# Sums of squares over channels in a gated state-space mixer: transposes and row sums in place of products with ones

## The edit

`SUM_BANK` and the products with ones go. TensorE transposes each 128x128 block of `ssum` instead, four of a half into each of the two gate banks, so that tokens lie on partitions. VectorE then sums each row of 128 with a reduction along the free axis, one reduction a half, and scales the sums in place. The second half's transposes wait for one more gate step, the first two gate products of the next group wait for `mean_square`, and a new semaphore `rows` orders the scaling behind the reductions.

```diff
@@ mixer_phase
         TG_BANK, Y_BANK, O_BANK = (m.bank[3], m.bank[2]), m.bank[4:6], m.bank[6:8]
-        SUM_BANK = TG_BANK[0]
@@ vector: mean_square
-                dve.wait_ge(s["ss"], 1 + 2 * g + 2)
-                dve.wait_ge(s["outsb"], 1 + TT * g + TT)
-                nc.vector.tensor_scalar(rms[:, :], SUM_BANK[:, 0:TT], 1.0 / (XT * P), RMS_EPS,
+                for hf in range(2):
+                    dve.wait_ge(s["ss"], 1 + 2 * g + hf + 1)
+                    if hf == 0:
+                        dve.wait_ge(s["outsb"], 1 + TT * g + TT)
+                    nc.vector.tensor_reduce(rms[:, 4 * hf:4 * hf + 4],
+                                            TG_BANK[hf][:, :].rearrange("p (t c) -> p t c", t=4), AX.X,
+                                            ALU.add).then_inc(s["rows"], 1)
+                dve.wait_ge(s["rows"], 1 + 2 * g + 2)
+                nc.vector.tensor_scalar(rms[:, :], rms[:, :], 1.0 / (XT * P), RMS_EPS,
                                         ALU.mult, ALU.add).then_inc(s["ms"], 1)
@@ tensor: project_gate
-                if st == 0:
+                if st < 2:
                     pe.wait_ge(s["ms"], 1 + g)
@@ tensor
-            def sum_over_channels(g, hf):
+            def turn_sums(g, hf):
                 pe.wait_ge(s["ssum"], 1 + SUMS * g + SUMS - 1 + hf)
-                pe.wait_ge(s["sg"], 1 + STEPS * g + STEPS - 1)
+                pe.wait_ge(s["sg"], 1 + STEPS * g + STEPS - 1 + hf)
                 for t in range(4):
-                    last = nc.tensor.matmul(SUM_BANK[:, 4 * hf + t:4 * hf + t + 1], ssum[:, hf, t * P:(t + 1) * P],
-                                            m.ones[:, :], start=True, stop=True)
+                    last = nc.tensor.transpose(TG_BANK[hf][:, t * P:(t + 1) * P], ssum[:, hf, t * P:(t + 1) * P],
+                                               m.ident[:, :])
                 last.then_inc(s["ss"], 1)
```

More of the change, by code:

```diff
@@ L883, in __init__ @@
             "tap", "conv", "mix", "xd", "sg", "ysb", "cbt", "gsum", "outsb", "ms", "inv", "wolo",
-            "yg", "ylo", "ssum", "wlo", "masked0", "masked1", "base_in", "a_in", "lb_in"])
+            "yg", "ylo", "ssum", "wlo", "masked0", "masked1", "rows", "base_in", "a_in", "lb_in"])
         self.raw_in = [ctx.enter_context(nc.semaphore(f"mx_raw_in{i}")) for i in range(3)]
@@ L1509, in _ @@
             start_at_one(dve, [s["turned"], s["mix"], s["sg"], s["ysb"],
-                               s["ms"], s["inv"], s["wolo"]])
+                               s["ms"], s["inv"], s["wolo"], s["rows"]])
             start_after_quad(dve, [s["gsum"], s["outsb"]])
@@ L1790, in tail @@
                     ip.project(pe, g + 1, 5)
-                    sum_over_channels(g, 0)
-                    sum_over_channels(g, 1)
+                    turn_sums(g, 0)
+                    turn_sums(g, 1)
                     b_dot_c(g + 1, 1)
```

## What the kernel has to compute

```python
proj = hidden_states @ in_proj_w.T
gate, xBC, dt = jnp.split(proj, [INTER, INTER + CONV_DIM], axis=-1)
xBC = silu(causal_conv4(xBC) + conv_b)
x, Bm, Cm = jnp.split(xBC, ...)
y = _ssd(x, Bm, Cm, D, dt, dt_bias)          # chunks of 128 tokens
yg = y * jax.nn.silu(gate)
yg_g = yg.reshape(Bsz, S, NG, GROUP)          # 8 groups of 1024 channels
rstd = jax.lax.rsqrt(jnp.mean(jnp.square(yg_g), axis=-1, keepdims=True) + EPS)
out = (yg_g * rstd).reshape(Bsz, S, INTER) * norm_w
return out @ out_proj_w.T
```

## The kernel as it stood

| | |
|---|---|
| time, median of 3 runs | 1529.77 us (1527.75 to 1530.61) |
| the profiled execution's own time | 1528.7 us |
| its span | 1526.9 us |
| mean granted TensorE clock | 0.991 |
| TensorE busy | 1484.1 us, 97% of the span |
| VectorE busy | 1291.0 us, 85% |
| GpSimd busy | 1151.8 us, 75% |
| ScalarE busy | 1017.4 us, 67% |
| line 1763, products with ones | 128 matmul records, median 250 ns, each with a weight load of 192 ns |
| line 1567, `mean_square` | 8 times, 156 ns |

### Its profile

One profiled execution on the slowest core, in us unless ns is written; L12 is line 12 of the kernel. 1 busy time (PEld: TensorE's weight loads), 2 busy tenths in 40 slices (PEclk: granted clock), 3 DMA queues, 4 the chain that ended last, 5 costly groups with the idle time before them and its releaser, 6 DMA issues. The chain is left out here.

```text
span 1526.9 us, 24483 instructions
## 1 busy us (share of the span) xinstructions
PE 1484.1 (97%) x7784; PEld 1219.2 (80%) x7784; DVE 1291.0 (85%) x1648; ACT 1017.4 (67%) x2154; POOL 1151.8 (75%) x917
## 2 busy tenths in 40 slices
PE   6979899999999999999999999999999999999998
PEld 4767788888888888888888888888888888888776
DVE  6689987998789987998789887998799988998675
ACT  4466777667766777667776777667776777667540
POOL 3016997699958997699858997699859997699830
PEclk9989999999999999999999999999999999999999
DMA  3026552544434442544434442544434442544201
GB/s 126 1 89 191 178 158 84 166 152 152 133 111 152 152 153 77 168 150 152 135 112 153 149 151 77 175 148 151 142 110 150 150 150 78 172 151 143 94 15 56
DMA packets 165680, 198.79 MB, mean 130 GB/s; under 512 B 21040, under 2 KB 86576, under 8 KB 165296
## 3 DMA queue, kind: packets, MB, share of 16 engines
q1 hardware_dynamic: 165552, 197.22, 39.6%
HBM read 160.98 MB, written 36.18 MB: 129 GB/s over the span
## 5 line engine op out<-in xcount | busy, mean ns | idle before, releaser
L166 PE MATMUL bank<-h_hi,mx_w_hi 128*128 128x512 f32 x1152 | 458.6, 398 | 4.7 <-POOL mx_w_lo L920 3.8
L167 PE MATMUL bank<-h_lo,mx_w_hi 128*128 128x512 f32 x1152 | 449.9, 391 | 0.0
L168 PE MATMUL bank<-h_hi,mx_w_lo 128*128 128x512 f32 x1152 | 449.1, 390 | 0.0
L976 DVE SCALAR_TENSOR_TENSOR mx_acc<-bank,mx_cw,mx_acc 128x510 f32<-128x510 f32 (+2 forms) x480 | 354.9, 745 | 44.8 <-ACT mx_acc L961 30.6
L1541 DVE TENSOR_TENSOR mx_mix<-mx_mix,mx_cbt 128x1536 f32<-128x1536 f32 x128 | 272.6, 2135 | 34.9 <-ACT mx_mix L1359 34.9
L1349 ACT ACTIVATE mx_mix<-mx_csb,ncs 128x256 f32<-128x256 f32 x512 | 217.9, 498 | 120.8 <-PE bank L1736 117.6
L166 PEld LDWEIGHTS bank<-h_hi,mx_w_hi 128*128 128x128 f32 x1152 | 217.0, 188 | 56.2 <-POOL mx_w_lo L920 4.1
L1233 POOL TENSOR_TENSOR mx_y<-mx_y,mx_sg 128x512 f32<-128x512 f32 x128 | 248.5, 1962 | 13.1 <-DVE mx_y L1549 13.0
L168 PEld LDWEIGHTS bank<-h_hi,mx_w_lo 128*128 128x128 f32 x1152 | 216.9, 188 | 46.0
L920 POOL TENSOR_TENSOR mx_w_lo<-mx_w_raw,mx_w_hi 128x512 fp32r<-128x512 f32 x144 | 187.6, 1304 | 85.5 <-ACT mx_w_hi L915 85.0
L167 PEld LDWEIGHTS bank<-h_lo,mx_w_hi 128*128 128x128 f32 x1152 | 217.2, 189 | 42.2
(11 more groups left out here) (171 smaller groups left out, 2245.5 us busy)
## 6 DMA issues: line engine op xcount, KB each, us to landing
mx_csb<-cs_rows SPq DMA_DIRECT2D x128, 512.0 KB, 4.1
mx_w_raw<-in_w_in SPq DMA_DIRECT2D x144, 256.0 KB, 3.9
x_squares<-mx_th SPq DMA_DIRECT2D x128, 256.0 KB, 2.0
mx_xd<-x_squares SPq DMA_DIRECT2D x512, 64.0 KB, 2.0
mx_wo_raw<-in_w_out SPq DMA_DIRECT2D x64, 256.0 KB, 4.2
res<-in_x SPq DMA_DIRECT2D x8, 256.0 KB, 4.7
out<-res SPq DMA_DIRECT2D x8, 256.0 KB, 2.0
f_base_raw<-in_base_wt SPq DMA_DIRECT2D x1, 1024.0 KB, 7.7
```

Of the source, the lines that this page charges most:

```text
L166: nc.tensor.matmul(out, w_hi, x_hi, start=first, stop=False)
L167: nc.tensor.matmul(out, w_hi, x_lo, start=False, stop=False)
L168: return nc.tensor.matmul(out, w_lo, x_hi, start=False, stop=last)
L976: self.nc.vector.scalar_tensor_tensor(dst, src[:, :, 0:SEQ - k], self.cw[:, c, TAPS - 1 - k:TAPS - k], dst, ALU.mult, ALU.add).then_inc(s[ ...
```

## Timing with the edit

New time over old: 0.9964, so close to no change.

The changed kernel takes 1524.19 us (median of 13 runs, 1520.0 to 1526.76) beside 1529.12 us of the kernel before (13 runs, 1527.65 to 1531.02). The ratio is 0.9964, with an interval of 0.9957 to 0.9971: 5.5 us faster, 4.4 to 6.6. The profiled execution took 1522.31 us with a span of 1520.5 us and a mean granted clock of 0.991, as before.

A forecast was written before the change was run, and what follows sets the result against it. TensorE was taken to bound the kernel; eight groups saving 0.59 us each gave 4.7 us, lowered to 4.2 us for a slower burst, with VectorE's reductions absorbed. That gave 1525.6 us, range 1523.8 to 1528.8.

The forecast's parts named there:

- TensorE bounds the kernel at the sums: At the sums TensorE, busy for 97% of the span, runs without a gap while VectorE and the others wait for it.
- The saving per group: Eight transposes replace 16 ones passes of 1.71 us: 0.59 us saved a group, or 0.35 to 0.5 by a slower burst.
- Two reductions of 0.68 us: VectorE's two 128x512 reductions out of PSUM take about 1.4 us a group, replacing a 0.16 us operation; gate products unaffected.
- VectorE catches up within a pair: VectorE's 68.8 us of waits for token products absorb the delay; the mix is read beyond 450 us, so TensorE never waits.
- The strongest way to a slower kernel: Transposed x, stored and reloaded, reaches token products late: 8 x (1.4 - 0.59) adds 6.5 us, 1536.3 us; slower had chance 0.08.
- The last group is worth nothing either way: In the last group the root comes about 0.5 us later, TensorE 0.6 us earlier; VectorE's small gaps take that up.
- The number: Whole kernel: 1525.6 us, range 1523.8 to 1528.8; chance 0.70 of being faster by over 0.2%.

## Looking back

### Why the time fell by 5.5 us, and where the prediction missed

The main cause of the measured outcome: TensorE, busy for 97% of the span, makes the sums over channels in 8 passes of 0.109 us in place of 16 passes of 0.107 us on average, and its next product ends 0.91 us sooner in each of 8 groups, 7.3 us in all. About 2 us of this are missing in the timed runs, and what the runs point to is a weight remainder that GpSimd finishes late. Two runs bound both halves. With the products with ones kept but made in one pass each, and no reduction at all, the kernel took 1521.98 us, 7.5 us below before. With the transposes and reductions, and GpSimd making the remainder before it masks the decay rows, it took 1521.64 us, 8.0 us below.

- **TensorE bounds the kernel at the sums, and the saving is worth its full size there.** Right. The step at each sum is still there at the end of the trace.
- **The saving per group, forecast at 0.35 to 0.59 us and taken as 0.525.** Too small, and this is the term of the sum that failed: it is 0.91 us. The price of eight transposes was read from two bursts in the tail, as 1.12 us in one and 1.36 us in the other. The 1.36 us is the length of the records from the first start to the last end, and both bursts have it; it takes in the last record, which overlaps the next product, and cannot be set against the 1.71 us between starts. From first to last start both take 1.09 us. And both have a pause in them, as four transposes wait for each tile of the normalised input: 0.32 us from the fourth to the fifth. The first burst, and one without a wait in the same trace of before, a few rows on:

```profile
1469.29 1.36 PE L146 MATMUL bank<-ident,mx_csb 128*128 128x128 f32 x8
...
1478.36 1.04 PE L146 MATMUL bank<-ident,f_xn 128*128 128x128 f32 x8
```

  Less the 0.27 us of the last one the second is 0.77 us for seven distances, 0.11 us each, and 0.87 us for eight, as the changed kernel shows. The Trainium skill ("TensorE: Matmul & The Clock Gate", section "LDWEIGHTS (loading the stationary operand)") gives a weight load as its columns divided by 1.2, in ns, 107 ns for 128 columns. The distances here are close to it, 0.109 us with 128 columns moving and 0.112 us with one, though the records of the loads themselves last 0.14 and 0.19 us; that the load sets the distance is inferred and not shown by a run. The other 0.08 us, the next product being shorter behind transposes, could be suspected from the trace of before: there it lasts 0.68 us behind the sums, and the same kind of product just after lasts 0.60.

```profile
438.04 0.60 PE L1701 MATMUL bank<-mx_acc 128*128 128x256 f32 x2
```

- **Two reductions of 0.68 us, forecast from an operation of the same size.** Right in price: 682 ns mean, 1.28 us for the pair. The gate products that wait for their result were not held up.
- **VectorE catches up within a pair, and TensorE does not notice.** This step failed too. The forecast looked at what reads the mix, beyond 450 us, and took that for the only consumer. Yet the same delay holds x's store, and by the order of SyncE's queue the decay rows, and by the order of GpSimd the weight remainder of the next pair's first projection. That had 2.3 to 3.6 us of slack, and the change takes 2.2 us of it, 1.28 by VectorE and 0.91 by TensorE coming sooner. What is left is used up in some groups: the projection follows after 0.32 and 0.34 us instead of 0.21 in one group of each of the two profiles. Without the reductions (leaving the sums unmade) the kernel took 1521.82 us; with each made twice 1527.85 us, only 1.5 us below before; with the remainder moved ahead of the mask 1521.64 us, and 1523.59 us with that and the reductions made twice.
- **The strongest way to a slower kernel, 6.5 us slower by transposed x arriving late at the token products.** It did not come, but its first half is what happens: x is late. What ends last is the remainder behind it and not the token product. With one reduction for each half of the tokens the reductions cost about 2 us (1523.26 and 1524.19 less 1521.82: 1.4 to 2.4), with two 6.0 us (1527.85 less 1521.82), of which the trace shows 3.4 us at the remainder and 1.3 us in the last group.
- **The last group is worth nothing either way.** It was worth its 0.91 us: in the trace the gain steps up by as much at the last sum and is there again at the end. With the reductions made twice that group loses 1.3 us.
- **The number.** 1525.6 us with a range of 1523.8 to 1528.8 was forecast, 4.2 us faster; 5.5 us (4.4 to 6.6) was measured, a median of 1524.19 us, near the range's lower end, and 10 of all 19 runs of the changed kernel lie below 1523.8 us. The two errors have opposite signs, 3.1 us of saving too little (7.3 less 4.2) and about 2 us of loss left out, so that the number came out near by luck and looks better than its terms.

What stays open: the 2 us are medians of runs that spread over 6.8 us, and intervals of the single runs with and without reductions overlap. The traces show far less. From ahead of the first sum to behind the last the gain is 6.8 and 6.9 us in the two profiled executions of the changed kernel, and 7.0 us without the reductions and with the remainder moved ahead; the late remainder takes only 0.1 to 0.2 us there. That the slower executions lose more to it is inferred from the two runs with the order changed, above all the one with the reductions made twice, and not seen in a trace of the changed kernel. Why 0.04 us is lost 3 us behind a sum is open too; it happens with transposes, also without reductions, and not with ones.

### What to carry to other kernels

Where few columns move, count passes and not columns: here a pass cost 0.11 us with 1, 2 or 128 columns moving. Read the distance between starts from a burst that has no wait in it, and never set the length of a row of overlapping records against a distance between starts. An engine that is off the critical path has slack to each of its consumers, also those behind it in a DMA queue and in another engine's order; follow the delay to the one with the least slack, and count the bound engine's own gain against that slack too. A small exchange in an engine's order can win back what such a delay costs: with the reductions made twice it won back 4.3 of 6.0 us.

### What the runs showed of the hardware

A pass with a 128x128 stationary tile follows the one before after 0.112 us where 1 or 2 columns move and 0.109 us where 128 do, while its own record lasts 250 to 273 ns; only behind the first pass with ones the second follows after 0.03 us. An fp32 product with one column of ones is two such passes, an fp32r product with two columns one. The Trainium skill ("TensorE: Matmul & The Clock Gate", section "Part 4: PE-mode transpose") gives about 275 ns for a 128x128 transpose in a kernel, beside a bf16 figure in isolation; the record of 273 ns here, in fp32, agrees, and what eight in a row cost is 109 ns each. The granted clock stayed at its upper level, 1.00, over the transposes and the 20 us around them (changed kernel: us, busy us of TensorE, weight loads, VectorE, ScalarE, GpSimd, then the clock, the share of the DMA engines and GB/s):

```profile
430.00:450.00 20.00, 20.00 (x96) 16.68 (x95) 19.27 (x25) 15.04 (x29) 10.48 (x8) 1.00 0.26 79
434.89:435.99 1.10, 1.10 (x10) 1.01 (x9) 1.06 (x2) 1.10 (x4) 1.10 (x2) 1.00 0.00 0
```
